# Cross attention's totals, inverses and output projection moved into the end of the fused stream

**Profiler page.** The page is one execution under the profiler, slowest core; times in us unless marked ns, Lnnn a source line. Parts: engine busy times, 40 slices in busy tenths (PEclk is TensorE's granted clock), DMA queues, the critical chain, the costliest instruction groups (busy, mean ns, idle before and its releaser), DMA issues. The chain is left out here.

```text
span 1266.8 us, 22829 instructions
## 1 busy us (share of the span) xinstructions
PE 1229.4 (97%) x9374; PEld 718.5 (57%) x9374; DVE 968.0 (76%) x851; ACT 827.9 (65%) x1086; POOL 146.2 (12%) x124
## 2 busy tenths in 40 slices
PE   8999999999999999999999999998887999999997
PEld 5555555555555555555555555553365777777774
DVE  6567777777877787777777777779666788888884
ACT  4677777767677776776777767666314666666662
POOL 0110100101011010110101101000002311111112
PEclk9999999999999999999999999999998899999999
DMA  6501101011010110101101010003160888777771
GB/s 223 177 2 34 34 1 34 1 34 34 1 34 1 34 35 1 34 1 34 30 5 34 1 34 1 1 2 117 42 227 9 279 278 269 250 269 248 252 248 58
DMA packets 56380, 107.91 MB, mean 85 GB/s; under 512 B 5875, under 2 KB 6003, under 8 KB 56273
## 3 DMA queue, kind: packets, MB, share of 16 engines
q1 hardware_dynamic: 53568, 101.55, 23.5%
q0 software_dynamic: 2720, 5.09, 1.7%
HBM read 95.57 MB, written 12.14 MB: 85 GB/s over the span
## 5 line engine op out<-in xcount | busy, mean ns | idle before, releaser
L532 DVE TENSOR_TENSOR p_sum<-p_sum,as_p 128x2048 f32<-128x2048 f32 x252 | 577.2, 2291 | 182.5 <-ACT as_p L499 181.7
L499 ACT ACTIVATE as_p<-as_s 128x1024 f32<-128x1024 f32 x512 | 496.5, 1023 | 120.8 <-PE as_s L424 120.5
L441 PE MATMUL as_o<-as_p,as_v 128*32 128x512 f32 x2048 | 247.1, 598 | 1.6 <-DVE o_acc L540 1.3
L376 POOL TENSOR_TENSOR as_c_lo<-as_c,as_c_hi 128x512 fp32r<-128x512 f32 x60 | 79.0, 1317 | 706.8 <-ACT as_c_hi L491 706.8
L424 PEld LDWEIGHTS as_s<-as_q_hi,as_k_hi 32*128 32x128 f32 x1024 | 49.2, 181 | 158.7 <-issue 146.1
L424 PE MATMUL as_s<-as_q_hi,as_k_hi 32*128 32x512 f32 x1024 | 129.4, 494 | 3.7 <-ACT as_p L499 3.7
L441 PEld LDWEIGHTS as_o<-as_p,as_v 128*32 128x32 f32 x2048 | 53.0, 109 | 125.0 <-issue 121.0
L424 PE MATMUL as_s<-as_q_lo,as_k_hi 32*128 32x512 f32 x1024 | 104.0, 391 | 0.0
L424 PE MATMUL as_s<-as_q_hi,as_k_lo 32*128 32x512 f32 x1024 | 103.7, 390 | 0.0
L1228 ACT ACTIVATE se_h<-se_ht,se_b_cur 128x128 f32<-128x128 f32 x128 | 36.6, 370 | 79.9 <-PE se_ht L1125 79.9
L483 ACT ACTIVATE as_k_hi<-as_proj,as_bk 128x512 fp32r<-128x512 f32 x63 | 43.6, 691 | 59.2 <-PE as_proj L405 59.1
(11 more groups left out here) (270 smaller groups left out, 1603.5 us busy)
## 6 DMA issues: line engine op xcount, KB each, us to landing
ei_wi<-w_in SPq DMA_DIRECT2D x32, 1024.0 KB, 5.2
ei_wo<-w_out SPq DMA_DIRECT2D x32, 1024.0 KB, 7.3
as_c<-ctx_t SPq DMA_DIRECT2D x16, 1024.0 KB, 5.3
slots_scratch<-as_zeros SPq DMA_DIRECT2D x10, 256.0 KB, 5.8
acc_scratch<-as_zeros SPq DMA_DIRECT2D x10, 256.0 KB, 6.0
pq_w<-xw_in SPq DMA_DIRECT2D x1, 2048.0 KB, 11.5
se_tokens<-slots_scratch SPq DMA_DIRECT2D x7, 256.0 KB, 7.4
x_sb<-x SPq DMA_DIRECT2D x4, 256.0 KB, 3.5
```

The lines of the kernel that those rows point to most:

```text
L376: nc.gpsimd.tensor_tensor(c_lo[b][:, d, :], c[:, d, :], c_hi[b][:, d, :].bitcast(F32), ALU.subtract).then_inc(c_lo_ready, 1)
L441: last = nc.tensor.matmul(o[j * D:(j + 1) * D, :], v[b][:, t, feats], p[step % PR][:, j * NQ:(j + 1) * NQ], start=(t == 0), stop=(t == KT ...
L499: nc.scalar.activation(p[step % PR][:, pair * 2 * NQ:(pair + 1) * 2 * NQ], s[r][:, :], ACT.Exp, scale=SCALE).then_inc(p_ready[step % PR], 1)
L532: nc.vector.tensor_tensor(sums, sums, p[step % PR][:, :], ALU.add).then_inc(p_summed[step % PR], 1)
```

**Timings so far.**

| | us |
|---|---|
| median of 3 runs | 1271.11 |
| lowest and highest run | 1267.26, 1273.58 |
| the profiled execution's own time | 1268.58 |
| its span in the profile | 1266.8 |
| PE, DVE, ACT, POOL busy in the span | 1229.4, 968.0, 827.9, 146.2 |
| mean granted TensorE clock | 0.993 |

**Reference program.**

```python
scores = jnp.einsum('bqhd,bkhd->bhqk', q, k) * scale
attn = jax.nn.softmax(scores, axis=-1)
ctx = jnp.einsum('bhqk,bkhd->bqhd', attn, v).reshape(B, Lq, E)
out = jnp.einsum('bqe,fe->bqf', ctx, out_proj_weight) + out_proj_bias
...
x = x + _L0_xattn_ref(_layernorm(x, axis=-1), ctx_1024, ...)
```

**Change tried.** The three parts of cross_output go into the last chunk of the stream and behind it, in the same program. The totals of groups 0 to 2 are made between the products of the last three doubles; the last two additions into p_sum are left out, and the total of group 3 is summed from p_sum and the two probability tiles as they are. Groups 0 and 1 are inverted by DVE's reciprocal, groups 2 and 3 by logarithm, exponential and a Newton step as before. The value bias, which went through a product with the output weights before, is added to the heads by ACT. The bound on the totals (good) is taken from row sums by the accumulators of ACT. Buffers of the stream are used again. cross_output stays for another path only.

```diff
+    xwo, xbo = late[0], late[1]
+    LAST = NCH - 1
+    SUMMED = STEPS - 2
+    totals, heads, guess, error = c, *(p[r][:, :].rearrange("p (g n) -> p g n", n=NQ) for r in range(2)), v[0]
+    inverse = [v[0][:, 3, :], guess[:, 1, :]]
+    OUTRIGHT = len(inverse)
+    ones = sb("ones", [P, D])
+    sums, top, spare = sb("sums", [P, 2 * NG]), sb("top", [P, 1]), [v[0][:, 2, :], guess[:, 0, :]]
+    total_last, out = s[2][:, 0:NQ], [s[t // 2][:, t % 2 * NQ:(t % 2 + 1) * NQ] for t in range(QT)]
...
+            def total(g):
+
+                bank, ready = (proj[:, :], KT * g + KT - 1) if g < NG - 1 else (total_last, SUMMED - 1)
+                pe.wait_ge(p_summed[ready % PR], turn(LAST, ready))
+                if g == 0:
+                    pe.wait_ge(ones_set, 1)
+                    pe.wait_ge(k_lo_ready, NG * NCH)
+                elif g < NG - 1:
+                    pe.wait_ge(total_kept, g)
+                rest = [p[step % PR] for step in range(ready + 1, KT * (g + 1))]
+                for k, row in enumerate([p_sum[:, g * HG * NQ:(g + 1) * HG * NQ]] + [r[:, :] for r in rest]):
+                    for j in range(HG):
+                        last = nc.tensor.matmul(bank[j * D:(j + 1) * D, :], ones[:, :], row[:, j * NQ:(j + 1) * NQ],
+                                                start=(k == 0), stop=(k == len(rest)))
+                last.then_inc(totalled, 1)
+
+            def project_heads():
+                pe.wait_ge(a.late_loaded, 16 * len(late))
+                for g in range(NG):
+                    pe.wait_ge(normed, g + 1)
+                    for t in range(QT):
+                        last = nc.tensor.matmul(out[t], heads[:, g, t * P:(t + 1) * P], xwo[:, g, :],
+                                                start=(g == 0), stop=(g == NG - 1))
+                        if g == NG - 1:
+                            last.then_inc(projected, 1)
...
                         project(*output_of(n, j), proj[:, :])
                     else:
                         outputs_behind(n, 2 * j - 2)
+                        if n == LAST and j >= DOUBLES - 3:
+                            total(j - DOUBLES + 3)
                     scores(n, 2 * j + 1)
                     if output_of(n, j):
                         outputs_behind(n, 2 * j - 2)
                     outputs_behind(n, 2 * j - 1)
             for step in (STEPS - 2, STEPS - 1):
                 outputs(NCH - 1, step)
+            total(NG - 1)
+            project_heads()
...
+            def keep_total(g):
+                act.wait_ge(totalled, g + 1)
+                nc.scalar.activation(totals[:, g, :], proj[:, :] if g < NG - 1 else total_last, ACT.Copy,
+                                     accum_out=sums[:, g:g + 1]).then_inc(total_kept, 1)
+
+            def add_bias(g):
+                act.wait_ge(scaled, g + 1)
+                nc.scalar.activation(heads[:, g, :], heads[:, g, :], ACT.Identity, bias=a.bv[:, g:g + 1]).then_inc(normed, 1)
...
+                    if n == LAST and j >= DOUBLES - 3:
+                        keep_total(j - DOUBLES + 3)
                     exps(n, 2 * j + 1)
...
+            act.wait_ge(p_used[1], turn(LAST, SUMMED - 1))
+            act.wait_ge(p_summed[1], turn(LAST, SUMMED - 1))
+            for g in range(OUTRIGHT, NG):
+                if g == NG - 1:
+                    keep_total(g)
+                act.wait_ge(total_kept, g + 1)
+                nc.scalar.activation(guess[:, g, :], totals[:, g, :], ACT.Ln).then_inc(logged, 1)
+            add_bias(0)
+            for g in range(OUTRIGHT, NG):
+                act.wait_ge(logged, g - OUTRIGHT + 1)
+                nc.scalar.activation(guess[:, g, :], guess[:, g, :], ACT.Exp, scale=-1.0,
+                                     accum_out=sums[:, NG + g:NG + g + 1]).then_inc(guessed, 1)
+            for g in range(1, NG):
+                add_bias(g)
+            for g in range(OUTRIGHT):
+                act.wait_ge(inverted, g + 1)
+                nc.scalar.activation(spare[g], inverse[g], ACT.Copy, accum_out=sums[:, NG + g:NG + g + 1]).then_inc(measured, 1)
...
-                    add_probabilities(n, 2 * j)
+                    if n < LAST or 2 * j < SUMMED:
+                        add_probabilities(n, 2 * j)
...
-                    add_probabilities(n, 2 * j + 1)
-            add_outputs(NCH - 1, NG - 1)
-
-
-def cross_output(nc, ctx, opened, u, wo, bo, bv, o_acc, p_sum, x_sb, good):
+                    if n < LAST or 2 * j + 1 < SUMMED:
+                        add_probabilities(n, 2 * j + 1)
+
+            def norm_outright(g, done):
+
+                dve.wait_ge(total_kept, g + 1)
+                nc.vector.reciprocal(inverse[g], totals[:, g, :]).then_inc(inverted, 1)
+                dve.wait_ge(o_added, NG * LAST + g + 1)
+                dve.wait_ge(inverted, done + 1)
+                nc.vector.tensor_tensor(heads[:, g, :], o_acc[:, g, :], inverse[g], ALU.mult).then_inc(scaled, 1)
+
+            def norm_guessed(g, done):
+
+                dve.wait_ge(guessed, g - OUTRIGHT + 1)
+                nc.vector.tensor_tensor(error[:, g - OUTRIGHT, :], totals[:, g, :], guess[:, g, :], ALU.mult).then_inc(checked, 1)
+                dve.wait_ge(checked, g - OUTRIGHT + 1)
+                nc.vector.scalar_tensor_tensor(error[:, g - OUTRIGHT, :], error[:, g - OUTRIGHT, :], 2.0, guess[:, g, :], ALU.subtract,
+                                               ALU.mult).then_inc(inverted, 1)
+                dve.wait_ge(o_added, NG * LAST + g + 1)
+                dve.wait_ge(inverted, done + 1)
+                nc.vector.scalar_tensor_tensor(heads[:, g, :], o_acc[:, g, :], -1.0, error[:, g - OUTRIGHT, :], ALU.mult,
+                                               ALU.mult).then_inc(scaled, 1)
+
+            dve.wait_ge(p_used[1], turn(LAST, SUMMED - 1))
+            norm_outright(0, 0)
+            add_outputs(LAST, NG - 1)
+            norm_outright(1, 1)
+            norm_guessed(2, 2)
+            norm_guessed(3, 3)
+            dve.wait_ge(a.late_loaded, 16 * len(late))
+            for t in range(QT):
+                nc.vector.tensor_tensor(x_sb[:, t, :], x_sb[:, t, :], xbo, ALU.add).then_inc(x_biased, 1)
+            dve.wait_ge(measured, OUTRIGHT)
+            nc.vector.tensor_reduce(top[:, :], sums[:, :], X, ALU.max).then_inc(bounded, 1)
+            dve.wait_ge(bounded, 1)
+            nc.vector.tensor_scalar(good[:, :], top[:, :], math.exp(SAFE), None, ALU.is_le).then_inc(bounded, 1)
+            for t in range(QT):
+                dve.wait_ge(projected, t + 1)
+                dve.wait_ge(x_biased, t + 1)
+                nc.vector.tensor_tensor(x_sb[:, t, :], x_sb[:, t, :], out[t], ALU.add).then_inc(bounded, 1)
...
-            with ExitStack() as s:
-                cross_output(nc, s, nc.Block, "", xwo, xbo, a.bv, o_acc, p_sum, x_sb, good)
```

More of the change, by code:

```diff
@@ L279, in _, with attend_stream @@
                                      bias=bq[:, g:g + 1]).then_inc(hi_ready, 1)
-def attend_stream(nc, ctx, opened, c_dram, o_acc, p_sum, a, late, late_dram, slots_dram, acc_dram, blanked):
+def attend_stream(nc, ctx, opened, c_dram, o_acc, p_sum, a, late, late_dram, slots_dram, acc_dram, blanked, x_sb, good):
     sb = lambda n, s, d=F32: ctx.enter_context(nc.sbuf_tensor(f"as_{n}", s, d))
@@ L309, in attend_stream @@
     blank_set, blank_numbered = map(sem, ("blank_set", "blank_numbered"))
+    xwo, xbo = late[0], late[1]
[7 more added lines that the diff above has]
+    total_last, out = s[2][:, 0:NQ], [s[t // 2][:, t % 2 * NQ:(t % 2 + 1) * NQ] for t in range(QT)]
+    ones_set, totalled, total_kept, scaled, x_biased, measured = map(sem, (
+        "ones_set", "totalled", "total_kept", "scaled", "x_biased", "measured"))
+    logged, guessed, checked, inverted, normed, projected, bounded = map(sem, (
+        "logged", "guessed", "checked", "inverted", "normed", "projected", "bounded"))
     o_done = p_used[PR - 1]
@@ L366, in _ @@
         def _(pool):
+            nc.gpsimd.memset(ones[:, :], 1.0).then_inc(ones_set, 1)
             nc.gpsimd.memset(zeros[:, :], 0.0).then_inc(blank_set, 1)
@@ L565, in cross_output @@
+            dve.wait_ge(bounded, 1)
[4 more added lines that the diff above has]
+                nc.vector.tensor_tensor(x_sb[:, t, :], x_sb[:, t, :], out[t], ALU.add).then_inc(bounded, 1)
+def cross_output(nc, ctx, opened, u, wo, bo, bv, o_acc, p_sum, x_sb):
     sb = lambda n, s, d=F32: ctx.enter_context(nc.sbuf_tensor(u + n, s, d))
@@ L576, in cross_output @@
     every = sb("co_every", [P, P])
-    widest = sb("co_widest", [P, 1])
     total = [ctx.enter_context(nc.psum_tensor(f"{u}co_total{g}", [P, NQ], F32)) for g in range(NG)]
@@ L582, in cross_output @@
         "co_biased", "co_projected", "co_added", "co_loaded_table"))
-    widened, bias_done, bias_added, topped = map(sem, ("co_widened", "co_bias_done", "co_bias_added", "co_topped"))
+    widened, bias_done, bias_added = map(sem, ("co_widened", "co_bias_done", "co_bias_added"))
```

(7 more changed lines are left out.)

**Predicted.** PE was taken as the bound, by the unbroken 14.0 us projection. Last value product 884.4, last total 887.5, projection 889.5 to 903.5, stage end 904.2: 8.1 us earlier, so 1263 us, between 1258 and 1268.

**After the run.** Faster: a run takes 0.73% less time than it did.

| | before | after |
|---|---|---|
| median of 11 runs, us | 1272.1 | 1261.71 |
| lowest and highest run | 1267.26, 1274.75 | 1258.96, 1265.66 |
| ratio to before, 95% interval | | 0.9927 [0.9914, 0.994] |
| span of the profiled execution | 1266.8 | 1257.5 |

The account below looks back on a forecast made before the run.

Parts of the forecast that it names:

- the stream's last value product ends: End of the stream: three totals of about 1.2 us enter the last doubles, moving this end from 882.83 to 884.4.
- last total done: Behind the last value product: the total of group 3 takes three rounds of 1.06 us, to 887.5.
- projection starts: Projection of the heads on PE, behind the last total's copy, logarithm and bias: starts at 889.5 instead of 897.60.
- projection takes: Unbroken projection on PE: the change can't shorten its 14.0 us, only move its start; it ends at 903.5.
- last addition ends: End of the stage, behind the projection: 904.2 instead of 912.30, 8.1 us earlier.
- one reciprocal of 512 columns: On DVE, for groups 0 and 1: about 3.3 us each, both done by 891, hidden because PE wants group two at 893.
- the three totals in the last doubles: Totals of about 1.2 us in the stream's last doubles: first two mostly hidden behind DVE's additions, third delays the last step.
- Copy, logarithm and bias: Three ScalarE operations on 128x512 between last total and projection: about 0.65 us each, from 887.5 to 889.5.
- The rival: Slow clock: the whole projection at half speed behind its idle gap, 28 us, giving 1277 us; chance of slower 0.04.

**Why the prediction was right.**

**The main cause.** The projection of the heads is 13.97 us of unbroken TensorE work that nothing in the change shortens. It starts 9.14 us earlier: 24.74 us instead of 33.88 behind a common point, the issue of the load of xwo, which lies ahead of everything that the change touches. The gain of the time (9.3 us, ratio 0.9927 [0.9914, 0.994]) is that. The prediction said just this, with a gain of 8.1 us and a time of 1263 us; measured were 9.3 us by the ratio, 10.39 us between the medians, and 1261.71 us. About 1.7 of the 9.14 us is the clock and not less work: in the profiled execution of the kernel before, the totals took 5.34 us, in a window with a mean granted clock of 0.58, where the kernel before with the bias alone moved to ScalarE made them in 3.64 us at 1.00. The prediction counted its 8.1 us from that same execution, so its gain held this part without pricing it.

**Place and reciprocals work together.** The measure here is the stretch from the common point to the last addition into x, 48.58 us before. Four kernels add the bias by ScalarE. With that alone, in the kernel before, the stretch was 48.84 us. With the reciprocals too, in a program of its own behind the stream, it was 44.67 (ratio to before 0.9977 [0.9963, 0.9991]). With the fusion too, but all four inverses by logarithm, it was 45.75 (0.9971 [0.996, 0.9983]). With both it is 39.44. So, small differences such as the copies with row sums included, the reciprocals alone bring 4.2 us, the place alone 3.1, both together 9.4, and 2.1 us of that appear only with both. The rows show why: in a program of its own the first reciprocal starts at 888.03, behind the copy of the first total, and its 3.35 us stand on the way to the projection. In the change it starts at 881.20, while the stream's last value product is still to come, and is done at 884.55, before the last total (885.89), so the projection doesn't wait for it.

**The clock blurs these sizes.** Behind an idle gap of PE the granted clock was about half in four of the six profiled executions: the totals of the kernel before and of the one with the new arithmetic alone took 5.34 us (3.64 at full clock), the projection of the one with all inverses by logarithm took 15.85 and that of the one with the bias alone 16.89 (13.97). The profiled execution of the change has no such stretch between the stream and the last addition. Taking the cost of these stretches out, by estimate, leaves 46.88 us for the kernel before, 45.92 with the bias alone, 44.2 with the new arithmetic alone (there ScalarE waited only 0.47 us for the first total, so the slow totals cost about that and not 1.7), 43.87 fused with logarithms and 39.44 for the change. Against the bias alone that is 1.7 for the reciprocals, 2.1 for the place and 6.5 for both. Whole runs say much the same: a straight line in the mean granted clock through all 80 runs of the six kernels (0.84 us less for each 0.001 of clock) puts these five, at 0.991 and in the same order, at 1269.6, 1268.4, 1265.9, 1266.0 and 1261.7 us. So at one clock the change gains 7.9 us on the kernel before. Against the bias alone it is 2.5, 2.4 and 6.7, so 1.8 us (95% interval 1.0 to 2.7) appear only with both. These runs come from two sessions and a slow stretch doesn't cost the same everywhere, so the sizes hold to a microsecond or so.

**What made up the parts.** With the fusion as it is, but the first three totals behind the last value product, the stretch was 41.77 us. So hiding those totals in the stream is worth 2.3 us. The step from an own program with the same arithmetic (44.67) to this, 2.9 us, is the meeting of the engines between two programs, the two additions left out, and about 0.5 us of slow clock; those three were not taken apart. The bias by ScalarE alone, put into the kernel before, left the time as it was (1.0002 [0.9987, 1.0017]); with the slow stretches taken out it was worth 1.0 us, and 1.2 by the line through the runs. The reciprocals, with the slow stretches taken out, were worth 1.7 us in a program of its own and 4.4 in the fused kernel, where all inverses by logarithm started the projection 4.4 us later.

**Step by step.** The prediction's times are on the scale of the kernel before, where the common point lies 0.40 us later; the measured ones are put on it by adding 0.40.

| step | predicted | measured |
|---|---|---|
| the stream's last value product ends | 884.4 | 883.71 |
| last total done | 887.5 | 886.29 |
| projection starts | 889.5 | 888.46 |
| projection takes | 14.0 | 13.97 |
| last addition ends | 904.2 | 903.16 |
| one reciprocal of 512 columns | 3.3 | 3.35, 3.34 |

The mechanism held at every step; two terms were too large. Of the three totals in the last doubles, the first two were said to be hidden and the third to delay the last step. So it was: the value products just ahead of the third start 13.98 us behind the common point before and 13.99 after, those behind it 0.9 us later, not the 1.6 that were forecast. The last total was priced at three rounds of 1.06 us, the length of one set of eight products by itself; back to back they follow each other at 0.86, and the three took 2.58 us. Copy, logarithm and bias, priced at 2.0 us together, took 2.17. The reciprocals were priced from a row of four columns and came out at 3.35 us. That the price was so close is partly luck: it rests on a difference of 0.02 us, and 0.01 more or less, the last digit of the row, would have moved it by 1.3 us. They stay hidden, as foretold, but not by much: the bias of group 1 was added at 891.18, and PE wanted it at 888.06 + 13.97 / 4 = 891.55.

**The rival.** The way to a slower time was said to be a projection at half speed behind an idle gap, 28 us long. Its sign was read rightly, since the totals behind a gap in the kernel before did run at a slow clock, and a slower time was given a chance of 0.04. It did not come to pass in the change, where the gap is 2.17 us and the clock stayed at 1.00. In the two kernels with longer gaps (6.59 and 5.58 us) it did, but only for its first part: it cost 1.9 and 2.9 us, not 14. The Trainium skill, in "TensorE: Matmul & The Clock Gate" (section "What's actually happening"), says that the throttled clock is the default and activity releases it, with the two levels 1.2 and 2.4 GHz. These windows agree: 0.50 to 0.58 of full speed, near the lower level, over the first 4 us behind a gap, and 1.00 later in the same unbroken work.

**What to carry to other kernels.**

When a stage of fixed, unbroken TensorE work ends a serial stretch, ask only when its first operand can be ready, and follow that chain back. Parts of a change need not add up: by estimate at full clock, replacing logarithm, exponential and Newton step by a reciprocal was worth 1.7 us where the totals came late, and 4.4 us where they were made between the products, because there the reciprocal was off the path. An expensive operation (a reciprocal of 3.35 us against 0.69 for a product of the same shape) is free on an engine that the bound doesn't use, as long as it starts early; two fitted here, with 0.4 us to spare on the second group, and with the totals made behind the stream the second one came 0.2 us late. When comparing parts of a change, look at the granted clock of each stretch first: shortening one wait may leave a longer gap elsewhere, and the slow clock behind it can hide the gain, as it did for the bias alone.

**What was not expected of the hardware.**

- A gap of 2.9 us on TensorE was followed by a slow clock in one execution and not in another, with the same work ahead of it: the totals behind it took 5.34 us in the kernel before and 3.64 us in the one with the bias alone. The time of whole runs goes with the mean granted clock: runs of the change lie between 1258.96 us at 0.994 and 1265.66 at 0.987, a spread of 6.7 us against a gain of 9.3.
- An activation with an accumulated sum leaves a second instruction of 0.18 to 0.21 us behind it. On the path to the projection that cost some 0.2 us: the logarithm started 0.12 us after the copy with the sum had ended (885.95 + 0.60, then 886.67), while the bias, behind a logarithm without one, started 0.09 us before that had ended (886.67 + 0.63, against 887.21).
- A logarithm followed by an exponential took two table loads of 1.28 us in every kernel here (882.21 and 887.93 after). The Trainium skill, in "ScalarE: Activation LUTs" (section "Table sets: the hidden batching unit"), says that one load serves both, since a set holds both functions. Here the measurement decides. After the change neither load holds the projection's start; with all inverses by logarithm the second one did (889.00 to 890.28).
